# Fetching three of the 104 embedding row tiles by SyncE, one transfer a row, with other PSUM banks and another slot order

**Profiler page.** One profiled execution on the slowest core, in us unless ns is written; L12 is line 12 of the kernel. 1 busy time (PEld: TensorE's weight loads), 2 busy tenths in 40 slices (PEclk: granted clock), 3 DMA queues, 4 the chain that ended last, 5 costly groups with the idle time before them and its releaser, 6 DMA issues.

```text
span 167.8 us, 5298 instructions
## 1 busy us (share of the span) xinstructions
PE 150.4 (90%) x2159; PEld 119.1 (71%) x2159; DVE 115.8 (69%) x317; ACT 99.5 (59%) x291; POOL 99.0 (59%) x108
## 2 busy tenths in 40 slices
PE   7278689898999979999899999999999999759994
PEld 5175466666668668876789878767898777559983
DVE  2535673867677989776977878679598767965510
ACT  3202437858876886765694679548866765823231
POOL 3777777777777777777777777777777500000000
PEclk9858999999999999999999999999999999999999
DMA  5931821117411111111111111111111100000000
GB/s 103 323 85 23 304 65 28 29 26 200 175 28 24 33 25 27 29 30 27 28 31 29 33 28 23 35 23 27 31 27 23 35 4 0 6 2 4 0 0 0
DMA packets 6380, 8.29 MB, mean 49 GB/s; under 512 B 3154, under 2 KB 4051, under 8 KB 6228
## 3 DMA queue, kind: packets, MB, share of 16 engines
q0 software_dynamic: 3328, 3.41, 9.1%
q1 hardware_dynamic: 2740, 4.37, 7.6%
q10 hardware_dynamic: 288, 0.17, 0.7%
HBM read 7.95 MB, written 0.00 MB: 47 GB/s over the span
## 4 chain that ended last, share of the span: by engine, by line
PE 76%; ACT 12%; DVE 6%; issue 3%; DMA 2%; ACTq 0%; DVEq 0%
PE ps L851 12%; PE ps L817 9%; PE ps L837 9%; PE ps L868 7%; PE ps L960 5%; PE ps L898 5%; ACT vsq L631 4%; PE ps L806 4%; PE ps L992 3%; PE ps L1029 3%; PE ps L1046 3%; DMA const_sb<-in_consts 2%; PE ps L1010 2%; ACT u L625 2%; PE ps L974 2%
## 5 line engine op out<-in xcount | busy, mean ns | idle before, releaser
L281 POOL DMA_INDIRECT emb<-in_tables,idx x104 | 98.8, 950 | 33.9 <-issue 31.4
L631 ACT ACTIVATE vsq<-ps 128x512 f32<-128x512 f32 x32 | 19.1, 598 | 14.6 <-PE ps L851 13.5
L837 PE MATMUL ps<-mix,es 128*64 128x64 f32 (+5 forms) x320 | 25.3, 280 | 0.5 <-ACT sumx L610 0.5
L837 PEld LDWEIGHTS ps<-mix,es 128*64 128x64 f32 x320 | 20.0, 136 | 5.2 <-issue 0.7
L851 PE MATMUL ps<-u,wg 64*128 64x128 f32 x256 | 22.9, 297 | 0.0
L412 DVE TENSOR_REDUCE ss<-vsq 128x16 f32<-128x512 f32 x32 | 21.7, 678 | 0.7 <-ACT vsq L631 0.7
L868 PEld LDWEIGHTS ps<-T 128*32 128x32 f32 x1024 | 11.7, 110 | 14.7 <-DVE T L422 8.5
L422 DVE TENSOR_TENSOR T<-ps,r 128x512 f32<-128x512 f32 x32 | 21.8, 680 | 0.1
L388 DVE TENSOR_TENSOR qe<-ps,emb 128x256 f32<-128x256 f32 (+2 forms) x32 | 11.9, 370 | 14.4 <-PE ps L817 14.1
L868 PE MATMUL ps<-T 128*32 128x34 f32 x1024 | 14.8, 198 | 7.3 <-ACT u L625 4.1
L817 PE MATMUL ps<-gram,et 128*128 128x128 f32 (+1 forms) x112 | 19.3, 290 | 0.6 <-ACT et L615 0.5
(11 more groups left out here) (137 smaller groups left out, 217.2 us busy)
## 6 DMA issues: line engine op xcount, KB each, us to landing
emb<-in_tables,idx POOLq DMA_INDIRECT x104, 2.4
wl_sb<-in_wlt SPq DMA_DIRECT2D x1, 1280.0 KB
w_sb<-in_w SPq DMA_DIRECT2D x2, 512.0 KB, 5.1
w_sb<-in_w SPq DMA_DIRECT2D x1, 768.0 KB
dn<-in_dense_t SPq DMA_DIRECT2D x1, 512.0 KB, 4.1
wsi_sb<-in_wsi_rows SPq DMA_DIRECT2D x1, 208.0 KB, 4.0
hot_sb<-in_hot SPq DMA_DIRECT2D x1, 160.0 KB, 3.9
wd_sb<-in_wdt SPq DMA_DIRECT2D x1, 128.0 KB, 4.6
```

The source lines that it names most:

```text
L281: nc.gpsimd.indirect_dma_start(emb[:, c % NBUF, t, :], None, tables, bass.IndirectOffsetOnAxis(ap=idx[:, at:at + 1], axis=0),).then_inc(ga ...
L631: nc.scalar.activation(vsq[:, m % 2, :].rearrange("p (h c) -> p h c", h=2), vp[m % 2], ACT.Square).then_inc(sq_ok, 1)
L837: last = nc.tensor.matmul(up[D * h:D * h + D, PROJ * s0:PROJ * (s0 + ns)], es[:, c % 2, t, :], mix[:, t, at:at + ns, :].rearrange("p b q - ...
```

**Starting point.**

- time, median of 3 runs (lowest to highest): 171.62 us (171.22 to 171.97)
- time of the profiled execution / its span: 169.61 us / 167.8 us
- TensorE (PE) busy: 150.4 us, 90% of the span
- VectorE (DVE), ScalarE (ACT) busy: 115.8 us (69%), 99.5 us (59%)
- GpSimd (POOL) busy: 99.0 us (59%), 104 gathers
- chain that ended last: PE 76%, ACT 12%, DVE 6%

**Computes.**

```python
e = jnp.stack([tbl_0[ids[:, 0]], ..., tbl_25[ids[:, 25]]], axis=1)     # 512 x 26 x 64
x = layer_norm(dense_t @ Wd.T, gd, bd)                                 # 512 x 128
y = layer_norm(jnp.einsum('bnd,ed->bne', e, Ws), gs, bs)               # 512 x 26 x 128
y = jnp.einsum('bne,pn->bep', y, Wsi)
y = jnp.swapaxes(layer_norm(y, gsi, bsi), 1, 2)                        # 512 x 32 x 128
T = jnp.concatenate([x[:, None, :], y], axis=1)
Z = jnp.einsum('bnd,bmd->bnm', T, T)
z = layer_norm(Z[:, TRIL_I, TRIL_J] @ Wl.T, gl, bl) * mask             # first 384 of 512 kept
h = jnp.concatenate([z, dense_t], axis=1)
h = jnp.maximum(h @ W_top1 + b_top1, 0.0)
h = jnp.maximum(h @ W_top2 + b_top2, 0.0)
y = h @ W_top3
```

**Patch.** Tile 12 (the last) of chunks 3, 5 and 7 is no longer fetched by GpSimd. SyncE fetches it, after its weight loads: 12 times it loads 32 row numbers into registers and issues 32 transfers of one row (256 bytes) each, 384 transfers in all. The row numbers come in as a new input and are added up by VectorE. `turn_rows` of the last window of these chunks (windows 15, 23 and 31) waits for all 128 transfers too. In chunks 5 and 7 SyncE waits for the buffer first. Beside that, the products of pairs (`gp`) leave the bank that they shared with `u` for bank 6, the linear layer and the first top layer move from bank 6 to bank 7, a wait of `products` for later `u` copies and one of `mix_rows` for product copies go, `keep_clock` (6 matmuls) goes, the fifth feature part has steps and semaphores of its own, and the steps of a slot stand in another order on PE, DVE and ACT, with 3 slots more at the end.

```diff
+LONE = (3, 5, 7)
...
+        lone_sb = sb("lone_sb", [1, 2 * P * len(LONE)], U32)
+        lone_idx = sb("lone_idx", [1, P * len(LONE)], U32)
...
-        gp = ps[:, 1, HP:HP + NG * C]
+        gp = ps[:, 6, 0:NG * C]
...
-        SLOTS = N + 4
+        SLOTS = N + 7
...
+            sp.dma_start(lone_sb[:, :], lone_ids).then_inc(ld_lone, 16)
             sp.dma_start(wsi_sb[:, :, :], wsi_rows).then_inc(ld_wsi, 16)
...
             sp.dma_start(w1_sb[:, 0:3, :], w1[:, 0:3, :]).then_inc(ld_top, 16)
             sp.dma_start(w2_sb[:, :, :], w2).then_inc(ld_top, 16)
+            sp.wait_ge(lone_ok, 1)
+            for i, c in enumerate(LONE):
+                if c >= NBUF:
+                    sp.wait_ge(es_ok, NW * (c - NBUF) + NW)
+                for r in range(0, P, 32):
+                    _, rows = nc.values_load_multi_w_load_instructions(
+                        lone_idx[0:1, P * i + r:P * i + r + 32], engines=[mybir.EngineType.SP], min_val=0, max_val=ROWS - 1,
+                        skip_runtime_bounds_check_because='an id is that of a row of its table')
+                    for j, row in enumerate(rows):
+                        sp.dma_start(emb[r + j:r + j + 1, c % NBUF, TILES - 1, :],
+                                     tables[bass.DynSlice(row, 1), :]).then_inc(lone_in[i], 16)
             sp.wait_ge(y_ok, NK)
...
-                    for t in range(t0, t1):
+                    for t in range(t0, t1 - (w == NW - 1 and c in LONE)):
...
             def turn_rows(m):
                 c, w = divmod(m, NW)
-                pe.wait_ge(gath[c % NBUF][w], 16 * (GROUP[w][1] - GROUP[w][0]) * (c // NBUF + 1))
+                lone = [w == NW - 1 and b in LONE for b in range(c % NBUF, c + 1, NBUF)]
+                pe.wait_ge(gath[c % NBUF][w], 16 * ((GROUP[w][1] - GROUP[w][0]) * len(lone) - sum(lone)))
+                if lone[-1]:
+                    pe.wait_ge(lone_in[LONE.index(c)], 16 * P)
...
-                if m >= 3:
-                    pe.wait_ge(g_copied, m - 2)
...
-                pe.wait_ge(u_copied, min(m + 3, N))
```

More of the change, by code:

```diff
@@ L47 @@
 GROUP = [(0, 4), (4, 8), (8, 10), (10, 13)]
+LONE = (3, 5, 7)
+ROWS = sum(VOCAB)
 TURN = [slice(0, 13), slice(13, 24), slice(24, C)]
@@ L85, in pairs, with tower @@
     return out + [(t1 - 2, t1 - 1)] * ((t1 - t0) % 2)
-def tower(nc, tables, ids, consts, hot, wst, wsi_rows, gs, bs, pair_shifts, wlt,
+def tower(nc, tables, ids, lone_ids, consts, hot, wst, wsi_rows, gs, bs, pair_shifts, wlt,
           dense_t, wdt, gd, bd, gl, bl, w1, b1, w2, b2, w3, out):
@@ L192, in tower @@
         turn_bank = [[fp, fp]] * LAST + [[ps[:, 0, :], ps[:, 1, :]]]
[L193 to L197, removed]
+        five_bank = [tp[:, 2 * P:3 * P]] * LAST + [ps[:, 3, 0:P]]
+        o_last = [ps[:, 2, 0:MAXD // 2], tp[:, 0:MAXD // 2]]
+        on_bank = [[fp] * 3] * LAST + [[ps[:, 3, :], fp, ps[:, 0, :]]]
+        l1_bank = [[fp] * 4] * LAST + [[ps[:, 4, :], ps[:, 4, :], ps[:, 5, :], ps[:, 5, :]]]
         l2_bank = [[fp] * 2] * (LAST - 1) + [[ps[:, 1, :]] * 2, [ps[:, 2, :], ps[:, 1, :]]]
-        l3_bank = [tp] * (LAST - 1) + [ps[:, 1, :], ps[:, 3, :]]
+        l3_bank = [tp[:, 3 * P:]] * (LAST - 1) + [ps[:, 1, 0:P], ps[:, 3, 0:P]]
         ld_first, ld_ids, ld_const, ld_wst, ld_ws, ld_wsi, ld_x, ld_dense, ld_vec, ld_pp, ld_wl, ld_top = [
@@ L204, in tower @@
         prep = sem("prep")
+        ld_lone, lone_ok = sem("ld_lone"), sem("lone_ok")
+        lone_in = [sem(f"lone_in{i}") for i in range(len(LONE))]
         idx_ok, wc_ok, mix_ok, row_ok, fill_ok, m_ok, wg_ok, bits_ok = [
@@ L217, in tower @@
             sem(n) for n in ("u_done", "u_copied", "v_done", "sq_ok", "ss_ok", "sd_ok", "r2_ok", "t_ok")]
-        x_in, g_done, g_copied, zclear, za_ok, zb_ok, fa_t, fb_t, f_ok = [
-            sem(n) for n in ("x_in", "g_done", "g_copied", "zclear", "za_ok", "zb_ok", "fa_t", "fb_t", "f_ok")]
+        x_in, g_done, g_copied, zclear, za_ok, zb_ok, fa_t, fb_t, f_ok, five_t, five_ok = [
+            sem(n) for n in ("x_in", "g_done", "g_copied", "zclear", "za_ok", "zb_ok", "fa_t", "fb_t", "f_ok", "five_t", "five_ok")]
         o_done, o_bn, o_mv, o_sd, o_r, on_ok, z_t, z_c = [
@@ L224, in tower @@
                              "out_ok")]
-        SLOTS = N + 4
+        SLOTS = N + 7
         HD = [-1, -1, 0, 0, 1, 1, 2, 2]
         W5_SLOT = 4
+        FIVE_AT, THIRD_AT = 3, 10
         WLM_SLOT = 5
@@ L321, in _ @@
                                     ids_sb[:, (NC + 1) * TILES:], ALU.add).then_inc(idx_ok, 1)
+            dve.wait_ge(ld_lone, 16)
+            nc.vector.tensor_tensor(lone_idx[:, :], lone_sb[:, 0:P * len(LONE)], lone_sb[:, P * len(LONE):],
+                                    ALU.add).then_inc(lone_ok, 1)
             dve.wait_ge(ld_wst, 16)
@@ L432, in turn_first @@
                         dve.wait_ge(fb_t, k)
+                        dve.wait_ge(five_t, k)
                 nc.vector.transpose(zt[:, TURN[part], 0:PROJ],
@@ L444, in low_features @@
             def low_features(k):
-                dve.wait_ge(f_ok, 2 * k + 1)
+                dve.wait_ge(f_ok, k + 1)
                 nc.vector.tensor_tensor(zf_lo[:, :, :], fp.rearrange("p (i b) -> p i b", i=NQ),
@@ L449, in low_of_last @@
             def low_of_last(h):
-                dve.wait_ge(f_ok, 2 * LAST + 1 + h)
+                dve.wait_ge(f_ok, LAST + 1 + h)
                 two = slice(2 * h, 2 * h + 2)
@@ L457, in moments_of_out @@
                 dve.wait_ge(o_done, k + 1)
-                nc.vector.bn_stats(obn[:, 0, :], o_bank[k]).then_inc(o_bn, 1)
+                nc.vector.bn_stats(obn[:, 0, :], fp).then_inc(o_bn, 1)
                 dve.wait_ge(o_bn, k + 1)
@@ L465, in scale_out @@
                 dve.wait_ge(o_r, k + 1)
-                nc.vector.tensor_scalar(on[:, :], o_bank[k][:, 0:USED], omv[:, 0:1], ors[:, 0:1],
+                nc.vector.tensor_scalar(on[:, :], fp[:, 0:USED], omv[:, 0:1], ors[:, 0:1],
                                         ALU.subtract, ALU.mult).then_inc(on_ok, 1)
@@ L488, in add_dense @@
                     dve.wait_ge(hd_ok, 4)
-                nc.vector.tensor_tensor(h1s[:, :, :], tp.rearrange("p (i b) -> p i b", i=4),
+                nc.vector.tensor_tensor(h1s[:, :, :], fp.rearrange("p (i b) -> p i b", i=4),
                                         h1d[:, :, k * BLK:(k + 1) * BLK], ALU.add).then_inc(hs_ok, 1)
@@ L497, in _ @@
             for n in range(SLOTS):
-                k = block_at(n, 6)
+                k = block_at(n, 9, LAST - 1)
                 if k is not None:
-                    moments_of_out(k)
+                    add_dense(k)
                 if 0 <= n - 1 < N:
                     rows_by_gram(n - 1)
+                if 0 <= n - WLM_SLOT < NQ:
+                    low_weights(n - WLM_SLOT)
+                k = block_at(n, 4, LAST - 1)
+                if k is not None:
+                    low_features(k)
+                if n == N - 1:
+                    low_features(LAST - 1)
+                if n == N + 2:
+                    moments_of_out(LAST - 1)
                 if 0 <= n - 4 < N:
@@ L508, in _ @@
                     scale_channels(n - 4)
+                k = block_at(n, 6, LAST - 1)
+                if k is not None:
+                    scale_out(k)
+                if n == 3:
+                    clear_turned()
+                if 0 <= n - 1 < N:
+                    invert_rows(n - 1)
                 if 0 <= n - 3 < N:
                     squares_of_channels(n - 3)
-                k = block_at(n, 4)
+                if n == 1:
+                    pair_coefficients(1)
+                k = block_at(n, 2)
                 if k is not None:
-                    low_features(k)
-                if 0 <= n - 1 < N:
-                    invert_rows(n - 1)
+                    turn_second(k)
                 if 0 <= n - 1 < N:
                     scale_rows(n - 1)
-                if n == 1:
-                    pair_coefficients(1)
-                k = block_at(n, 0)
+                if n == 0:
+                    pair_coefficients(0)
+                k = block_at(n, 1)
                 if k is not None:
                     turn_first(k, 0)
+                if n == N + 2:
+                    scale_out(LAST - 1)
+                k = block_at(n, 5, LAST - 1)
+                if k is not None:
+                    moments_of_out(k)
                 k = block_at(n, 1)
@@ L525, in _ @@
                     turn_first(k, 1)
[L526 to L540, removed]
             turn_first(LAST, 0)
@@ L667, in copy_five @@
             def copy_five(k):
-                act.wait_ge(fb_t, k + 1)
-                nc.scalar.activation(zf5[:, :], five_bank[k][:, 0:BLK], ACT.Copy).then_inc(f_ok, 1)
+                act.wait_ge(five_t, k + 1)
+                nc.scalar.activation(zf5[:, :], five_bank[k], ACT.Copy).then_inc(five_ok, 1)
             def std_of_out(k):
@@ L693, in copy_y @@
                 act.wait_ge(m3_done, k + 1)
```

(194 more changed lines are left out.)

**Effect.**

| | before | after |
|---|---|---|
| time, median | 171.45 us | 262.16 us (261.98 to 263.18, 4 runs) |
| ratio after / before | | 1.541, 95% interval 1.532 to 1.550 |
| span of the profiled execution | 167.8 us | 261.4 us |
| TensorE busy | 150.4 us | 160.4 us |
| GpSimd busy, gathers | 99.0 us, 104 | 95.9 us, 101 |

The ratio is the recorded one, with its interval, and not the quotient of the two medians, which is 1.529.

A forecast was written before the change was run, and what follows sets the result against it. SyncE's row issue was taken to bound the kernel: last row landing at about 188 us, 32.5 us of tail, 3.8 us of median above span, making 224 us, and 10 us of register loads: 235 us, range 190 to 297 us.

The forecast's parts named there:

- The deadline: SyncE's 384 transfers before window 31 is turned: 96 us, 0.25 us each; no profile row shows transfers that cheap.
- Cost of a row: SyncE's issue of one row: 0.38 us, from one small load; 384 transfers take 146 us.
- Register loads: Loading 384 address registers on SyncE: an added estimate of 10 us, with no profile row behind it.
- The tail: From window 31's turning to the span's end: 32.5 us stay, as last windows and top layers wait for it.
- Start, landing and margin: SyncE free at 39.6 us; last row lands 2.4 us after issue; median 3.8 us above the span.
- What the change could have gained: Rows issued in 0.25 us or less, TensorE's shorter waits and 3 x 1.25 us of gathers: 168 us; faster 0.14.

**Why the prediction was right, and which terms were off.**

**The main cause.** The kernel became 90.7 us slower because SyncE needs 0.479 us to issue a row of an embedding table and 184 us for 384 of them, where the work wanted them within 96 us. (0.479 us is the mean with the loading of the address registers.) TensorE stood 87.9 us waiting for the three tiles, and everything behind them, in the fixed order of steps, stood with it. With 64 rows a tile fetched that way and the other 64 in one transfer from a fixed place the kernel took 169.5 us, no slower than before; with the new banks and order of steps but all tiles gathered by GpSimd it took 171.2 us (ratio 0.999, 0.995 to 1.003). So the loss is all in the rows that come too late.

**The deadline.** The prediction divided the time between the end of SyncE's weight loads and the turning of window 31 (the last window; turning is TensorE's first step on it and the one that needs the rows) by the number of rows, 0.25 us each, and held that no issue of the kernel before was so cheap. This was right in its mechanism, and it is why the kernel became slower as forecast. With fixed addresses, so that no register is used (and the rows are not those of the ids), a row still took 0.299 us, and the time was 190.8 us.

**Cost of a row.** The prediction took 0.38 us from the one small load of a single row. Within a batch the distance was 0.41 us, and over all rows, less the batch loads, (186.3 - 25.7) / 384 = 0.418 us, where 186.3 us lie between the end of the last weight load and the last issue. That is 14.6 us more than the predicted 146 us. That 0.38 us came so near is in part luck: a row without registers took 0.299 us, 31 us less over 384 rows, and the register work beside each row, which the prediction had no term for, added 0.119 us a row, 46 us.

**Register loads, the term that was mis-sized.** The prediction added 10 us as an estimate with no row behind it, and no row of the kernel before has such a load. Twelve batches at 2.14 us are 25.7 us, 15.7 us more. Registers cost twice, once in these loads and once at each row: taking them out altogether saved 71 us (262.2 to 190.8 us), which is 25.7 us and 46 us.

**The tail.** It was predicted to stay at 32.5 us behind the turning of window 31, and this step failed: it took 36.6 us. The 4.1 us lie in two places. Of them 1.6 us lie between that turning and the first top layer of the third block, a stretch of 15.3 us, in the kernel before 13.7 us. The other 2.5 us lie in that layer, whose 24 matmuls took 5.39 us in place of 2.88. In both places the granted clock, the last but two figure of a stretch, was below 1.00:

```profile
224.78:240.00 15.22, 12.86 (x227) 9.24 (x227) 7.91 (x19) 7.97 (x24) 0.00 (x0) 0.84 0.01 3
240.00:250.20 10.20, 10.09 (x66) 9.70 (x67) 4.21 (x8) 1.65 (x6) 0.00 (x0) 0.74 0.01 2
...
240.11 5.39 PE L995 MATMUL ps<-zn,w_sb 128*128 128x128 f32 x24 [0.33 <-ACT zn L710]
```

The slow layer does not come from the wait for rows. With the new banks and order and all tiles gathered by GpSimd it took 4.58 us, and with each of the three tiles in a single transfer 5.45 us, and in neither did TensorE wait more than 2.3 us for rows. It came with the new order, in the profile of every kernel that has it, and the prediction had put the new order at nothing here.

The 1.6 us come with the wait: with the new order and all tiles gathered the same stretch took 13.7 us, as before. In the stretches of the changed kernel the granted clock was half for as long as TensorE stood, and behind the wait it took some microseconds to come back:

```profile
76.00:81.00 5.00, 0.00 (x0) 0.00 (x0) 0.00 (x0) 0.00 (x0) 3.78 (x5) 0.50 0.11 27
...
101.00:106.00 5.00, 5.00 (x47) 3.87 (x48) 1.08 (x4) 1.59 (x5) 3.78 (x5) 0.57 0.13 27
106.00:111.00 5.00, 5.00 (x69) 3.43 (x69) 2.45 (x7) 2.62 (x8) 3.78 (x5) 1.00 0.18 32
```

The mean clock was 0.57 in the five microseconds after the first wait, and 1.00 after them. A clock of 0.50 is 1.2 of 2.4 GHz. The Trainium skill, in TensorE: Matmul & The Clock Gate, What's actually happening, says that the throttled clock is the default and activity releases it; this trace agrees, with 0.50 through the last 25 us of the first wait, in which no matmul ran. That the 1.6 us are the half clock behind the wait is read from these rows; no run tried it alone. With fixed addresses, where the last wait was only 3.88 us, the stretch took 16.3 us, so in these profiles this cost does not go with the length of the wait.

**Start, landing and margin.** SyncE's last weight load ended at 37.5 us, not 39.6 (-2.1 us); the last row was there 1.0 us after its issue, not 2.4 (-1.4 us); the median lay 0.8 us above the span of the profiled execution, not 3.8 (-3.0 us). This last term is scatter and no cost of the kernel: in both kernels the time of the profiled execution was 1.8 us above its own span, but the one profiled before was faster than the median, and the one after slower. Together, from the 234.3 us that the prediction's terms add up to: 234.3 + 14.6 + 15.7 + 4.1 - 2.1 - 1.4 - 3.0 = 262.2 us, the measured time. The prediction's 235 us was too low by 27 us, mostly by two terms of SyncE's issue; its range of 190 to 297 us was wide enough to hold that.

**What the change could have gained.** The prediction held that three gathers fewer and the new order bring little, and put the time at 168 us if the rows came without delay. With each of the three tiles fetched in a single transfer from a fixed place, so with next to no issue cost, the kernel took 169.2 us (ratio to the kernel before 0.987, 0.981 to 0.992). The order alone brought nothing; the gathers were worth 1.9 of the 3.75 us that they take on GpSimd. TensorE had no wait for gathers in the kernel before. With the new order and all tiles gathered it had 4.3 us of them, while its waits for copies of `u` (4.1 us before) were gone. That this is why fewer gathers help is read from the waits; no run had fewer gathers with the old order.

**Issue and movement.** The transfer engines were idle while SyncE issued: their share was 0.01 between 165 and 223 us. The Trainium skill, in Perfetto Trace Analysis, What "DMA-bound" means, names as a bound of its own the case in which the issuing engine's track is solid with transfers, and says that such a stretch is the making of descriptors and not the movement of data. The trace agrees that it is not the movement, with rows that land 1.0 us after the last issue. The track was not solid, though: the transfer instructions took 384 x 0.225 = 86 of the 184 us, and register work and gaps the rest. Whether descriptors are made in the 0.225 us no run here shows.

**What to carry to other kernels.**

Before moving a gather from GpSimd to single transfers of another queue, divide the time until the first consumer by the number of transfers and compare it with the distance from issue to issue in the trace, not with the time to landing; here there were 0.25 us for each, and each took 0.48 us. Count the loads of address registers too, batch by batch. In this program, with a fixed order on every engine, late tiles cost their full lateness (87.9 us of waits, 90.7 us of time), and tiles that were just in time cost nothing, so the share of work that can be moved is a threshold: 64 rows a tile fitted, with nothing to spare, and 128 did not.

**What the runs showed of the hardware.**

- A gather of 128 rows by GpSimd takes 1.25 us from one to the next. The same 128 rows, one transfer each by SyncE with addresses from registers, took 61 us (128 x 0.479), 49 times as long.
- The stretch in which 32 registers are loaded from SBUF held SyncE 2.14 us more than the distance of two rows, 67 ns a register; with addresses from registers two more instructions a row take 66 ns, and 0.12 us of each row's distance is in no instruction's row. With fixed addresses a row took 0.299 us in all. What fills the 0.12 us was not tested.
- TensorE's granted clock fell for a stretch also without a long wait. In the kernel with the new order and all tiles gathered, after a stretch in which TensorE was busy 1.47 of 3.40 us, the mean clock was 0.63 over the next 4.6 us, and 24 matmuls took 4.58 us in place of 2.88. The same layer took 4.46 to 5.45 us in the profiles of all five kernels with the new order. Why it came with the new order and not with the old one, in which TensorE has similar gaps there, was not tested.
